# Scan inputs of every fourth channel made by GpSimd instead of VectorE

## The edit

For channels 3, 7, ..., 59, ScalarE copies the delta from its PSUM slot to one of two buffers in SBUF, ahead of the exponential of the channel in front. GpSimd makes `dbx` of these 15 channels from the copy, behind its product of the first channel of the group. VectorE leaves these out. The two sets of sums of a group of four move from behind the spreads of the third and fourth channel of the next group to behind those of the fourth channel and of the first of the group after.

```diff
+        delta_wide = [region("ssm", SEQ) for _ in range(2)]
+        def on_pool(e):
+            return e % GROUPS == GROUPS - 1 and e < DI - 1
+        def on_dve_upto(e):
+            return sum(not on_pool(i) for i in range(e + 1))
# GpSimd
+            def added(j):
+                e = GROUPS * j + GROUPS - 1
+                pool_e.wait_ge(delta_copied, j + 1)
+                if j:
+                    pool_e.wait_ge(scanned, e - GROUPS + 1)
+                pool_e.tensor_tensor(dbx[e % GROUPS], bx, delta_wide[j % 2], ALU.mult).then_inc(pool_dbx_ready, 1)
+            pool_e.wait_ge(bx_ready, 1)
             for e in range(DI - 2):
+                j, g = divmod(e, GROUPS)
                 to, of = product(e)
                 pool_e.tensor_tensor(to, of, cn, ALU.mult).then_inc(prod_ready, 1)
+                if g == 0 and j < PER - 1:
+                    added(j)
# ScalarE
+            def copy_delta(e):
+                j = e // GROUPS
+                act.wait_ge(delta_spread, e + 1)
+                if j >= 2:
+                    act.wait_ge(pool_dbx_ready, j - 1)
+                act.activation(delta_wide[j % 2], slot(e), ACT.Copy).then_inc(delta_copied, 1)
             for e in range(DI):
                 j, g = divmod(e, GROUPS)
+                if e + 1 < DI and on_pool(e + 1):
+                    copy_delta(e + 1)
-                act.wait_ge(dbx_ready, e + 1)
+                if on_pool(e):
+                    act.wait_ge(delta_copied, j + 1)
+                else:
+                    act.wait_ge(dbx_ready, on_dve_upto(e))
# VectorE
             def scan(e):
-                dve.wait_ge(dbx_ready, e + 1)
+                if on_pool(e):
+                    dve.wait_ge(pool_dbx_ready, e // GROUPS + 1)
+                else:
+                    dve.wait_ge(dbx_ready, on_dve_upto(e))
             for e in range(DI - 1):
-                added(e + 1)
+                if not on_pool(e + 1):
+                    added(e + 1)
                 scan(e)
# TensorE
-                if j and g >= 2:
+                if j and g == 3:
                     pe.wait_ge(prod_ready, GROUPS * j)
-                    ins = add_products(j - 1, g - 2)
-                    if g == 3:
-                        ins.then_inc(prod_summed, 1)
+                    add_products(j - 1, 0)
+                if j > 1 and g == 0:
+                    add_products(j - 2, 1).then_inc(prod_summed, 1)
+            add_products(PER - 2, 1).then_inc(prod_summed, 1)
```

More of the change, by code:

```diff
@@ L184, in hybrid_kernel @@
         stack_in = [sem(f"stack_in{g}") for g in range(GROUPS)]
+        delta_copied, pool_dbx_ready = sem("delta_copied"), sem("pool_dbx_ready")
         delta_spread, da_ready, dbx_ready, scanned, prod_ready, prod_summed, y_done = map(
@@ L612, in _ @@
             for e in range(DI - 1):
-                added(e + 1)
+                if not on_pool(e + 1):
+                    added(e + 1)
                 scan(e)
-            dve.wait_ge(dbx_ready, DI)
+            dve.wait_ge(dbx_ready, on_dve_upto(DI - 1))
             dve.wait_ge(da_ready, 2 * DI)
```

## The program it belongs to

```python
delta, Bv, Cv = xs @ W_delta, xs @ W_B, xs @ W_C
deltaA = exp(einsum('bld,dn->bldn', delta, A))
deltaB = einsum('bld,bln->bldn', delta, Bv)
def step(state, inp):
    state = dA_i * state + dB_i * x_i[:, None, :]
    y = einsum('bdn,bn->bd', state, C_i)
    return state, y
```

## Where the time went without the edit

| what | value |
|---|---|
| median of 3 runs | 389.75 us (389.65 to 395.25) |
| profiled execution, own time | 390.67 us |
| its span | 388.8 us |
| VectorE busy | 314.8 us, 81% |
| GpSimd busy | 206.1 us, 53% |
| TensorE busy | 262.1 us, 67% |
| ScalarE busy | 150.2 us, 39% |

### Its profile

One profiled execution on the slowest core, in us unless ns is written; L12 is line 12 of the kernel. 1 busy time (PEld: TensorE's weight loads), 2 busy tenths in 40 slices (PEclk: granted clock), 3 DMA queues, 4 the chain that ended last, 5 costly groups with the idle time before them and its releaser, 6 DMA issues. The chain is left out here.

```text
span 388.8 us, 4170 instructions
## 1 busy us (share of the span) xinstructions
PE 262.1 (67%) x1396; PEld 100.9 (26%) x1396; DVE 314.8 (81%) x247; ACT 150.2 (39%) x244; POOL 206.1 (53%) x101
## 2 busy tenths in 40 slices
PE   5978998997946356536644663465356578689883
PEld 1437776763400000000000000000000043236521
DVE  1089999945699999999999999999999993324732
ACT  1065766661633333333333333333333350215430
POOL 1244999950057677777777777777777750000000
PEclk9898999999975665565556656665665599998998
DMA  6000000000200000000000000000000000000000
GB/s 211 32 0 2 2 0 0 0 1 0 62 20 2 0 0 1 0 0 2 0 0 1 0 0 2 0 0 0 1 0 0 0 3 0 12 15 0 0 0 27
DMA packets 2494, 3.82 MB, mean 10 GB/s; under 512 B 687, under 2 KB 1712, under 8 KB 2480
## 3 DMA queue, kind: packets, MB, share of 16 engines
q1 hardware_dynamic: 2348, 3.58, 3.2%
q10 hardware_dynamic: 132, 0.07, 0.1%
HBM read 2.59 MB, written 0.26 MB: 7 GB/s over the span
## 5 line engine op out<-in xcount | busy, mean ns | idle before, releaser
L343 POOL TENSOR_TENSOR pool<-pool 128x1024 f32<-128x1024 f32 x62 | 145.8, 2351 | 85.2 <-DVE pool L608 83.3
L608 DVE TENSOR_TENSOR_SCAN pool<-ps,pool 128x1024 f32<-128x1024 f32 x63 | 143.6, 2280 | 0.2 <-ACT ps L434 0.2
L432 ACT ACTIVATE ps<-ps,ssmw 128x1020 f32<-128x1020 f32 x64 | 69.5, 1085 | 134.7 <-DVE pool L600 134.7
L919 PE MATMUL ps<-pool,picks 96*128 96x512 bf16 x120 | 55.1, 557 | 69.3 <-DVE pool L608 69.3
L600 DVE TENSOR_TENSOR pool<-pool,ps 128x1024 f32<-128x1024 f32 x64 | 76.3, 1194 | 1.2 <-PE ps L900 1.2
L925 PE MATMUL ps<-pool,chosen 128*32 128x512 f32 x256 | 58.1, 999 | 24.1 <-POOL pool L343 21.7
L919 PEld LDWEIGHTS ps<-pool,picks 96*128 96x128 bf16 x120 | 7.6, 107 | 137.5 <-DVE pool L608 112.6
L397 ACT ACTIVATE pool<-ps 128x1024 f32<-128x1024 f32 x36 | 34.7, 1024 | 20.5 <-PE ps L822 20.5
L822 PE MATMUL ps<-cst,pool 128*128 128x128 f32 x288 | 36.4, 282 | 3.8 <-DVE pool L215 3.8
L822 PEld LDWEIGHTS ps<-cst,pool 128*128 128x128 f32 x288 | 32.8, 144 | 10.3 <-issue 10.3
L786 PE MATMUL ps<-zero_bf 128*128 128x512 bf16 x121 | 32.1, 413 | 2.6 <-POOL zero_bf L299 1.4
(11 more groups left out here) (127 smaller groups left out, 192.4 us busy)
## 6 DMA issues: line engine op xcount, KB each, us to landing
ssmw<-ssm_w_dram SPq DMA_DIRECT2D x1, 896.0 KB, 8.6
pool<-pool SPq DMA_DIRECT2D x12, 64.0 KB, 2.0
offw<-offset_w_dram SPq DMA_DIRECT2D x1, 576.0 KB, 6.4
cst<-const_dram SPq DMA_DIRECT2D x1, 426.0 KB, 7.0
xq<-x_dram SPq DMA_DIRECT2D x2, 128.0 KB
out_dram<-fin SPq DMA_DIRECT2D x2, 128.0 KB
convw<-conv_w_dram SPq DMA_DIRECT2D x1, 144.0 KB, 6.9
pool<-w_up_dram SPq DMA_DIRECT2D x2, 64.5 KB
```

The lines of the kernel that those rows point to most:

```text
L343: pool_e.tensor_tensor(to, of, cn, ALU.mult).then_inc(prod_ready, 1)
L432: act.activation(decay[:, :, 1:HW], decay[:, :, 1:HW], ACT.Exp, scale=wt["a"][:, PER * g + j:PER * g + j + 1]).then_inc(da_ready, 1)
L608: dve.tensor_tensor_scan(state[e % GROUPS], slot(e), dbx[e % GROUPS], 0.0, ALU.mult, ALU.add)\
L919: ins = pe.matmul(slot(e)[:, column_half(c)], picks[:, j * 128:(j + 1) * 128], stack[0:96, g * SEQ + c * BANK:g * SEQ + (c + 1) * BANK], s ...
```

## Forecast, written ahead of the run

VectorE was taken to bound the scan loop, with GpSimd level after the change. A period falling from 13.3 to about 12.3 us over 15 groups gives 15 us, counted as 14, for 376 us, range 373 to 383.

## Timing with the edit

The edit saved 3.4% of the run time.

| | before | after |
|---|---|---|
| median | 394.84 us (10 runs, 389.65 to 395.98) | 380.3 us (10 runs, 375.05 to 381.75) |
| ratio, 95% interval | | 0.966 (0.959 to 0.973) |
| profiled execution, own time | 390.67 us | 381.68 us |
| its span | 388.8 us | 379.9 us |
| first scan to first half scan of the last channel | 207.58 us (107.16 to 314.74) | 193.69 us (108.32 to 302.01) |

A forecast was written before the change was run, and what follows sets the result against it.

The forecast's parts named there:

- VectorE sets the pace and a product is worth 1.12 us: Scan loop: VectorE busy without a gap; one product in four removed, four channels' work falls from 13.3 to 12.2 us.
- ScalarE's copy lengthens the chain from a freed slot to the scan of the channel in front: Scan loop: chain about 3.45 us against 3.32 of VectorE's work, a new wait of 0.1 to 0.2 us per four channels.
- GpSimd takes 5 x 2.35 us with 0.1 between operations, 12.2 in all, no slack: Scan loop: GpSimd's five products per four channels come out level with VectorE at some 12.2 us, without stretching.
- The moved sums land in gaps of TensorE: TensorE in the scan loop: the moved sums keep their 1.94 us each and fall where TensorE idles.
- The first group gives some back: 14 us in all for 15: First group of the loop: a delta takes six matmuls there, so 14 us gained instead of 15 over 15 groups.
- The strongest way to the other side: Scan loop: VectorE's traffic slows GpSimd to 2.75 us, period about 14.1, kernel 402 us; slower by over 2% had chance 0.05.
- The time, 376 us, from 389.75 less 14: Whole kernel: forecast 376 us, 8 times in 10 between 373 and 383; faster by over 2% had chance 0.84.
- the stages behind the loop stay: After the scan loop: the remaining stages were forecast unchanged, with no gain or loss counted.

## Looking back

### Why the prediction held

The kernel became 3.4% faster, 394.84 to 380.3 us in the medians. The cause is that VectorE, which set the pace of the scan loop without a gap, makes 15 of its 64 products no longer. This was shown by giving it the time back: with an equal product (bx from SBUF times a PSUM slot, 1.19 us) put where each of the 15 had been, and all else of the change kept, the scan loop took 207.58 us, as before the change, against 193.69 with it. Moving the sums alone left the loop at 207.58 too.

Point by point:

- *VectorE sets the pace and a product is worth 1.12 us.* Right. VectorE is busy without a gap through the loop before, and after but for 0.10 us a group and one wait in the first group; each other group of four is shorter by 1.03 us, 13.25 to 12.22.
- *ScalarE's copy lengthens the chain from a freed slot to the scan of the channel in front, and costs 0.1 to 0.2 us a group.* Right, and hidden from the column of idle times: it shows as 4.57 us for two scans in a row, where they take 4.47 in a kernel without the copies and without GpSimd's extra products. So 0.10 us.
- *GpSimd takes 5 x 2.35 us with 0.1 between operations, 12.2 in all, no slack.* A little too dark. Its operations follow one another every 2.30 to 2.32 us, five take 11.6, and it waits 0.62 us a group of 12.22. It did not stretch beside VectorE's work: 2.354 us against 2.351 before.
- *The moved sums land in gaps of TensorE.* Right, but they do more than that, and the prediction had counted them as nothing. With the change kept and the sums at their old places the group took 13.34 us and the loop 209.32: the sums (1.94 us) then start late, behind GpSimd's last product, hold up the spread of the fourth channel, and the chain through the copy carries the delay to VectorE. The gain needs them moved, though they give none themselves.
- *The first group gives some back: 14 us in all for 15.* Right. Its spread takes six matmuls and 2.44 us, VectorE waits 1.51, and this group is 0.5 us longer than before: 14 x 1.03 - 0.5 = 13.9 us is what the loop lost.
- *The strongest way to the other side: GpSimd at 2.75 us an operation, 402 us.* It did not happen here, and one run shows what could bring such a loss about. With the change kept and a product of two SBUF operands added on VectorE in each group, that product took 2.66 us when it began behind a GpSimd operation and 1.20 when it began ahead of one, GpSimd's next two operations took 5.81 us for 4.66, and the kernel took 412.34 us. The same product with one operand in PSUM took 1.19 us and left GpSimd at 2.355; VectorE's own products and scans in the loop have an operand in PSUM.
- *The time, 376 us, from 389.75 less 14.* The loop's share was right, 13.9 us, and the medians differ by 14.5; the level was 4 us off. The three runs behind 389.75 took 389.65, 389.75 and 395.25 us, and ten runs have a median of 394.84: that two of the three lay near 390 was chance, and the forecast stood on it. The other step that was off is "the stages behind the loop stay": they do in their work, but not in their time.

That last point, from the profiles. From the first half scan of the last channel to the end took 74.06 us in the profile before and 77.89 after. It is no effect of the change: with only the sums moved it was 78.01 us, with the change and VectorE's product put back with its PSUM operand 74.24, with the change and the sums at their old places 73.30. The stretches that differ lie in one attention step, where TensorE's granted clock falls to half. Here are stretches of 3 us, before and then after, where the same step comes 13.1 us earlier. The columns are the stretch, its length, the busy us of TensorE's matmuls, its weight loads, VectorE, ScalarE and GpSimd, each with the number of instructions, then TensorE's granted clock (1.00 being 2.4 GHz and 0.50 being 1.2 GHz, and a value between them a mean over both), the DMA share and GB/s:

```profile
350.00:353.00 3.00, 3.00 (x18) 2.28 (x18) 0.69 (x1) 1.19 (x2) 0.00 (x0) 1.00 0.00 0
353.00:356.00 3.00, 3.00 (x17) 1.73 (x14) 2.23 (x3) 0.80 (x3) 0.00 (x0) 0.83 0.00 0
356.00:359.00 3.00, 2.80 (x12) 1.73 (x11) 0.60 (x3) 2.95 (x14) 0.00 (x0) 0.60 0.00 0
```

```profile
343.00:346.00 3.00, 1.93 (x12) 1.67 (x13) 1.17 (x3) 2.85 (x14) 0.00 (x0) 1.00 0.00 0
346.00:349.00 3.00, 3.00 (x14) 2.21 (x12) 1.83 (x3) 0.04 (x1) 0.00 (x0) 0.60 0.00 0
349.00:352.00 3.00, 3.00 (x8) 2.16 (x7) 1.23 (x1) 1.89 (x8) 0.00 (x0) 0.50 0.00 0
352.00:355.00 3.00, 3.00 (x13) 1.26 (x13) 1.40 (x2) 0.44 (x2) 0.00 (x0) 0.50 0.00 0
355.00:358.00 3.00, 3.00 (x20) 1.82 (x17) 0.20 (x1) 1.50 (x8) 0.00 (x0) 0.69 0.00 0
```

Before, the low clock fell mostly on 356 to 359, where ScalarE takes exponentials (2.95 us of 3.00 busy) and TensorE first multiplies zeros that nothing waits for (354.60 to 356.98) and then waits for ScalarE's results, so it cost little. After, it began behind them, in 346 to 349, and lasted into 355 to 358, through matmuls that the step waits for. Ahead of the fall TensorE was busy for 3.00 of 3.00 us before (350 to 353) and for 1.93 of 3.00 after (343 to 346), so these rows do not show what sets it off. From the first of those exponentials to the copy of the step's result, ScalarE's rows stand 355.20 to 369.23 before and 342.09 to 360.39 after, 14.0 and 18.3 us. The step's 4.3 us more cover the 3.83 by which the stretches behind the loop differ; the rest of them differs by 0.4 us the other way. The Trainium skill, "TensorE: Matmul & The Clock Gate", "Part 1: The HAM clock gate", describes a gate that passes half or all of the clock by recent activity and whose phase against the kernel is not fixed. The two levels agree with these rows (0.50 and 1.00). Each kernel was traced in one execution, so it is not shown that the untraced ones, 4 to 5 us apart, differ by the same thing, and why the clock falls early or late was not tested.

### What to carry to other kernels

When one engine is busy without a gap through a loop, price the offload by that engine's start-to-start time, and then follow the new hand-overs as one chain from the freed buffer to the instruction that waits: here an extra copy of 1.02 us cost only 0.10 us a group, and with the sums in its way the chain cost 1.1 us more a group and took the gain. Before giving GpSimd work beside VectorE, look at where VectorE's operands lie: with one in PSUM the two ran side by side, with both in SBUF they took turns. And where the times of one kernel lie some us apart, compare the changed stage by its own length in the traces before believing a difference of medians of three.

### What the runs showed of the hardware

- A VectorE product of 128x1024 float32 with both operands in SBUF took 1.20 us when it began ahead of a GpSimd operation, which then took 2.91 us for 2.35, and 2.66 us when it began behind one, and GpSimd's next two took 5.81 us for 4.66; the product with one operand in PSUM took 1.19 to 1.20 us either way and cost GpSimd nothing (2.355 us).
- GpSimd ran five products of 2.35 us back to back with starts 2.30 to 2.32 us apart; there was no gap of 0.1 us between its operations when no wait held them.
- An attention step took 14.0 us where the granted clock fell to 1.2 GHz mostly beside ScalarE's exponentials (a mean of 0.60 of full speed over 3 us there), and 18.3 us where it fell behind them (0.50 to 0.69 over 9 us).
